# The batch loop of a linear-attention layer written out as straight code

**Trace summary.** The page is one execution under the profiler, slowest core; times in us unless marked ns, Lnnn a source line. Parts: engine busy times, 40 slices in busy tenths (PEclk is TensorE's granted clock), DMA queues, the critical chain, the costliest instruction groups (busy, mean ns, idle before and its releaser), DMA issues.

```text
span 2621.7 us, 64185 instructions
## 1 busy us (share of the span) xinstructions
PE 2449.6 (93%) x24576; PEld 1403.3 (54%) x24576; DVE 2013.5 (77%) x3966; ACT 1114.2 (43%) x1921; POOL 511.4 (20%) x522
## 2 busy tenths in 40 slices
PE   5889999999999999999999999999999999997776
PEld 2445555555555555555555555555555555553333
DVE  5546878888887888788787888878887887876675
ACT  2444444444443444444444444434444444442221
POOL 2101122122221212221221222112222212221111
PEclk9999999999999999999999999999999999999998
DMA  5232233323322332332332333233233223312210
GB/s 166 66 82 72 69 98 87 86 76 94 99 73 80 87 84 77 96 80 74 97 87 74 88 95 87 70 87 95 72 89 95 68 85 94 92 54 58 57 57 33
DMA packets 158990, 214.95 MB, mean 82 GB/s; under 512 B 19312, under 2 KB 119760, under 8 KB 154448
## 3 DMA queue, kind: packets, MB, share of 16 engines
q1 hardware_dynamic: 158672, 210.63, 28.9%
HBM read 74.24 MB, written 33.55 MB: 41 GB/s over the span
## 4 chain that ended last, share of the span: by engine, by line
PE 84%; DVE 9%; issue 3%; ACT 2%; SPq 1%; DMA 1%; POOL 0%; DVEq 0%; POOLq 0%; ACTq 0%
PE bank_y L384 23%; PE bank_a L384 23%; PE bank_x L384 13%; PE bank_kf L423 4%; PE bank_qf L467 4%; PE bank_x L496 4%; PE kv_ps L441 2%; PE bank_nm L485 2%; PE bank_nm L483 2%; PE bank_nm L484 2%; PE kv_ps L446 2%; PE kv_ps L444 2%; DVE k_feat_lo L678 2%; PE bank_x L394 1%; PE bank_a L394 1%
## 5 line engine op out<-in xcount | busy, mean ns | idle before, releaser
L795 POOL TENSOR_TENSOR rstd<-mean_var,minus_half 128x1 f32<-128x1 f32 x256 | 166.8, 652 | 1800.0 <-DVE mean_var L633 1800.0
L552 ACT ACTIVATE k_feat<-bank_kf 128x512 f32<-128x512 f32 x512 | 305.7, 597 | 259.9 <-PE bank_kf L423 250.7
L678 DVE TENSOR_TENSOR k_feat_lo<-k_feat 128x512 bf16<-128x512 f32 x512 | 361.7, 711 | 66.8 <-ACT k_feat L552 61.3
L685 DVE TENSOR_TENSOR q_feat_lo<-q_feat 128x512 bf16<-128x512 f32 x512 | 355.3, 704 | 31.3 <-ACT q_feat L561 28.2
L561 ACT ACTIVATE q_feat<-bank_qf 128x512 f32<-128x512 f32 x512 | 305.5, 597 | 166.4 <-PE bank_qf L467 140.2
L567 ACT ACTIVATE at_hi<-bank_x 128x512 f16<-128x512 f32 x128 | 76.4, 597 | 397.7 <-PE bank_x L496 397.7
L384 PE MATMUL bank_a<-xt_hi,wqkv_hi 128*128 128x512 f16 x480 | 186.4, 388 | 46.7 <-POOL xt_lo L777 25.9
L441 PE MATMUL kv_ps<-v_hi,k_feat 128*128 128x33 f16 x2048 | 208.9, 179 | 15.1 <-DVE k_feat_lo L678 13.6
L423 PE MATMUL bank_kf<-omega_s,stack_k 98*128 98x128 f16 x2048 | 200.6, 220 | 17.7 <-DMA stack_k<-half_norm 8.9
L384 PE MATMUL bank_y<-wffn_hi,yt_hi 128*128 128x512 f16 x512 | 196.2, 383 | 17.3 <-DVE yt_lo L733 15.5
L467 PE MATMUL bank_qf<-stack_q,omega_s 98*128 98x256 f16 x1024 | 197.5, 274 | 15.2 <-ACT q_feat L561 15.2
(11 more groups left out here) (118 smaller groups left out, 6079.6 us busy)
## 6 DMA issues: line engine op xcount, KB each, us to landing
xt_f<-xt SPq DMA_DIRECT2D x33, 1024.0 KB, 5.4
stack_k<-t_hi_k SPq DMA_DIRECT2D x256, 128.0 KB, 2.4
stack_q<-t_hi_q SPq DMA_DIRECT2D x256, 128.0 KB, 2.4
rows<-x SPq DMA_DIRECT2D x128, 256.0 KB, 2.8
out<-rows SPq DMA_DIRECT2D x128, 256.0 KB, 2.1
stack_k<-t_lo_k SPq DMA_DIRECT2D x128, 128.0 KB, 2.4
stack_q<-t_lo_q SPq DMA_DIRECT2D x128, 128.0 KB, 2.4
q_feat<-wqkv SPq DMA_DIRECT2D x2, 768.0 KB, 5.0
```

The source lines that it names most:

```text
L552: nc.scalar.activation(k_feat[:, i % 2, :], bank_kf[:, :], ACT.Exp, scale=1.0 / WS).then_inc(S["k_exp"], 1)
L678: v.tensor_tensor(k_feat_lo[:, u, :], k_feat[:, u, :], k_feat_hi[:, u, :], ALU.subtract).then_inc(S["kfl"], 1)
L685: v.tensor_tensor(q_feat_lo[:, at, :], q_feat[:, at, :], q_feat_hi[:, at, :], ALU.subtract).then_inc(S["qfl"], 1)
```

**Timings so far.**

| what | value |
|---|---|
| time, median of 3 runs | 2619.83 us (2619.74 to 2621.43) |
| the profiled execution's own time | 2623.43 us |
| its span | 2621.7 us, 64185 instructions |
| PE busy | 2449.6 us (93%) |
| DVE busy | 2013.5 us (77%) |
| ACT busy | 1114.2 us (43%) |
| POOL busy | 511.4 us (20%) |
| mean granted TensorE clock | 0.982 |
| chain of waits | PE 84%, DVE 9%, issue 3%, ACT 2% |
| instruction transfers (two queues) | 3.42 MB and 0.89 MB |

**Computes.**

```python
def attn(x):                       # x: 8 x 2048 x 512, 16 heads of 32, 128 features
    qkv = x @ Wqkv + bqkv
    q, k, v = split_heads(qkv)
    f = lambda t: exp(t @ omega - 0.5 * sum(t * t, -1))
    q1, k1 = f(q), f(k)
    k_sum, k_v = sum(k1, rows), k1.T @ v          # over the 2048 rows of a batch
    out = (q1 @ k_v) / (q1 @ k_sum + 1e-6)
    return merge_heads(out) @ Wout + bout

x = layernorm(x + attn(x))
pooled = x.reshape(..., 8, 64).sum(-2)
x = layernorm(x + x @ weight.T + pooled @ disha)
```

**Patch.**

`slots` no longer makes a loop on the engine: the nine passes are written out one after another when the program is built, for every engine. The batch is then a constant everywhere: waits are on constants, the transfers' indices are constants, and no pass ends in a branch. The lists, the order of the work and the number of matmuls stay as they are.

```diff
             def iteration(b):
                 for c in range(CPB):
                     slot(b, c)
-            iteration(0)
-            iteration(1)
-            with eng.Fori(2, B) as b:
-                iteration(b)
-            iteration(B)
+            for b in range(B + 1):
+                iteration(b)
             slot(B, CPB)
```

**Estimate beforehand.** TensorE was taken to bound the kernel, so only what stops it matters. Removing five returns at about 5.5 us each saves 28 us: 2619.8 - 28 = 2592 us, range 2584 to 2600 us; register arithmetic counted nothing.

**After the run.** Run time went down by 1.3%.

The kernel with the batch loop written out takes 2590.74 us (median of four runs, 2584.48 to 2590.95), against 2620.63 us (2619.74 to 2622.79) before: by these medians 29.9 us less. The ratio on record, 0.9871 (95% interval 0.9858 to 0.9884), is a little lower than that of these two medians, 0.9886. Two other measures agree with it: the profiled executions differ by 2621.7 - 2589.1 = 32.6 us of span, and 13 later executions of the kernel before had a median of 2623.57 us (2615.61 to 2626.42), 32.8 us above 2590.74 us.

The account below looks back on a forecast made before the run.

Parts of the forecast that it names:

- The main cause: At TensorE's jump back to the loop's top: five stops of 3.75 to 4.19 us while code is brought in afresh.
- The slow clock behind a stop: Behind TensorE's stops: granted clock 0.96 after the first; whole price from pass lengths, excesses of 5.2 to 6.2 us.
- Five returns, and no stop at the entry of the loop: Passes 2 to 7: six looped passes give five returns, each with a stop; the straight entry shows none.
- Register arithmetic: In front of waits and transfers: off the path, given nothing, as pass 1 and the loop's interior keep TensorE equally full.
- The sum: Whole kernel: five returns at about 5.5 us each save 28 us, taking 2619.8 us to 2592 us.
- The way to the other side: Six passes: straight code on five engines causes two instruction stops, 11 us per pass, ending near 2658 us; slower given 0.03.

**Why the prediction was right.**

2592 us (2584 to 2600) was forecast and 2590.74 us came. The cause named is the one that the runs show, and its price was sized well; one small term was missing, and two accidents made up for it (see the sum).

**The main cause.** With the loop, TensorE jumped back to the top of the body five times, and each time it stopped for about 4 us until the code there had arrived; the stops were 19.8 us in sum on the path that sets the end. Three runs fix this on TensorE's return. With all registers and branches kept, but each pass a loop of one trip, so that no return is taken, the stops were gone and the kernel took 2590.9 us. With TensorE alone in the loop and the other engines in straight code, it took 2621.91 us, as long as before. With the old loop and one instruction at its top that announces the return, so that the code can be brought in ahead, the stops shrank to 1.6 us in sum and the kernel took 2601.2 us, although the same jumps were taken. In each stop of the plain loop a 16 KB packet started on the instruction queue that grew when TensorE alone looped (q8); with the announcement none fell between the last matmul of a pass and the first of the next. The Trainium skill states the rule in "Runtime: NRT & Kernel Launch", section "Instruction fetch mechanics": a taken branch whose target isn't among the code at hand has to wait for a fetch of it. These traces agree, at 3.75 to 4.19 us a jump in the kernel before.

**The slow clock behind a stop.** The forecast took the price of a stop from pass lengths, 5.2 to 6.2 us, rather than from the 4 us of the stop itself, since the granted clock was 0.96 in the stretch behind the first one. That was right. After 4.19 us of idling the granted clock was 0.50, the lower level of 1.2 GHz, from 789.80 to 793.60 us, and matmuls started 0.43 us apart instead of 0.21 us until it rose again. A pass is four chunks of rows; the first chunk behind a stop took 78.86, 78.36, 78.29, 78.30 and 78.28 us; in the run with loops of one trip, which has the registers but no stops, it took 76.63 to 76.65 us. That is 2.2, 1.7, 1.65, 1.65 and 1.65 us, about 8.9 us in sum. Of these, 7.8 us passed between the first projection of the chunk and its first product with `norm_w` (4.88, 4.52, 4.33, 4.35 and 4.33 us against 2.92 us), at the lower clock; the other 1.1 us no run takes apart.

**Five returns, and no stop at the entry of the loop.** The forecast counted five stops for six passes in the loop. Right: TensorE's waits before hold exactly five issue stops in passes 2 to 7, and after the change TensorE waits nowhere in passes 2 to 6 for anything but another engine's result.

**Register arithmetic was given nothing.** This step failed, though it was small. Pass 1 and the loop's interior were read as equally full, but a chunk in the middle of a pass took 75.00 us in the loop and 74.85 us in straight code. With every return removed but the registers kept, passes 2 to 6 took 4.3 us more than straight code. TensorE lost it in waits for `k_feat_lo` from VectorE: 5.0 us in that run and 4.1 us with the loop, but 0.3 us in straight code and 0.7 us when only TensorE kept its registers. So the cost comes from the registers of other engines. That they are VectorE's own rests on the name in that wait; no run looped VectorE alone.

**The sum.** The forecast was 28 us, all of it for stops and the slow clock behind them. That term was sized well. Against the run with loops of one trip, the chunks that hold the stops were 20.1 us longer (79.31, 79.08, 79.23, 78.86 and 78.93 us against 75.06 to 75.09 us), and the first chunks behind them 8.9 us, together 29.0 us. With the 4.3 us of registers, which the forecast left out, that makes 33.3 us. Without the first chunk behind the fifth stop, which lies in pass 7, it is 31.6 us, where passes 2 to 6 did become 31.0 us shorter. So the forecast saving was some 5 us too small, and that it landed within 1.3 us of the measured time is luck, of two kinds. It started from 2619.83 us, the median of three executions, where 13 later ones of the same kernel had a median of 2623.57 us. And pass 0, which the change doesn't touch, took longer in the profiled execution after: pass 2 began 1.7 us later there.

**The way to the other side.** The rival was that straight code would make the engines stop for instructions in every pass, which would have ended near 2658 us. It didn't come: straight code ran at 301 us a pass without one such stop on TensorE in passes 2 to 6, and the two instruction queues moved less, 3.86 MB against 4.31 MB.

**What the forecast didn't see.** The other engines' returns stopped them as well. With TensorE alone written out, the kernel took 2604.9 us, with VectorE idle for 4.55 us at one of its own returns and 9.6 us lost in the first chunks of the passes behind the five returns. In the kernel before, these stops fell beside TensorE's: VectorE was idle for 5.73 us at the first return, but the trace puts that down to a result that itself waited for TensorE, so it named TensorE's stops alone. Writing out only the engine that the trace blamed leaves the kernel 14 us slower than writing out all five (2604.9 against 2590.74 us).

**What to carry to other kernels.**

A loop with a long body (here about 25 packets of 16 KB a pass on the instruction queue that grows with TensorE's loop) pays at every return: about 4 us here, and on TensorE the slow clock behind it, 1.4 to 2 us more. No run tried a shorter body. Look in the trace for issue stops that recur once per trip. Write the loop out on all engines, not just on the one that is seen to stop, because the others' stops may lie beside it; where the code must stay short, announcing the return recovers about two thirds of it (2601.2 us, against 2590.74 us written out and 2620.63 us with the plain loop). Price such a stop from the lengths of whole trips with and without it, for the engine's idle time alone leaves out the clock.

**What else the runs showed of the hardware.**

- The instruction that announces a branch took the return's cost on TensorE from about 4 us to 0.3 us of waiting (1.6 us over five).
- A loop's end whose branch isn't taken cost TensorE 0.10 us, with whatever register work stands there (0.12 us between two starts instead of 0.02 us). The Trainium skill's "Advanced Engine Details and Errata", section "Control Flow Timing", gives about 108 ns for a compare and branch, and this trace agrees.
- The loop's register work on engines that are not the bottleneck reached the path by fractions: 0.15 us a chunk, and over five passes 15 to 19 waits of TensorE of at most 0.3 us each, where straight code had one.
- Pass 0, which is the same code in all of these kernels, differs from execution to execution by its clock: from 30 to 60 us the granted clock was 0.94 before, 0.89 in the written-out kernel, and 1.00 in the run with loops of one trip, whose pass 2 began 4.8 us earlier than the written-out kernel's. One execution of the written-out kernel took 2584.48 us at a mean clock of 0.988, the other three 2590.59 to 2590.95 us at 0.986. Differences of a few us in total time should be read from the passes.
